# A decoder layer in one kernel: in the cross-attention the output product of a tile is queued one tile later, two normalisations move to ScalarE, and the parts of the gate move one step

## The chip, the cores and the metric

One core of a Trainium2 chip runs the kernel. Its engines have queues of their own and meet only at semaphores: TensorE (PE: matrix products into PSUM, and transposes, which are products with the identity), VectorE (DVE), ScalarE (ACT), GpSimd (POOL) and SyncE (SP, which here only issues DMAs). The metric is the device time of one launch in microseconds (us).

## The reference, cut to what matters

`x` is 2 x 1024 tokens of 256 values, all in float32; the context has 154 rows for each of the two sequences.

```python
x = x + _L0_attn_ref(_layernorm(x), ...)     # a Mamba2 block and an MLP, with residuals of their own
x = x + _L0_xattn_ref(_layernorm(x), ctx_1024, ctx_1024, Wq, bq, Wk, bk, Wv, bv, Wo, bo, masks)
x = x + _L0_ffn_ref(_layernorm(x), Wg, Wup, bup, Wdown, bdown)

# cross-attention, 16 heads of 16
scores = jnp.einsum('bqhd,bkhd->bhqk', q, k) / 4      # masked entries are set to the smallest float
attn = softmax(scores); ctx = attn @ v; return ctx @ Wo.T + bo
# FFN: 12 experts of 1024, three of them for each token
topw, sel = top_k(x @ Wg, 3); cw = softmax(topw) scattered to 12 experts
y = sum over experts of cw * (gelu(x @ Wup + bup) @ Wdown + bdown)
```

Both normalisations that the change touches are `(x - mean) / std` without weights: that of a token ahead of the query product, and that of the gate, whose result is also the row that the FFN works on.

## The kernel before

The 2048 tokens are 16 tiles of 128 (NT), four tiles are a group (TG), so there are four groups (NG). The kernel runs the Mamba part, the MLP, the cross-attention and the FFN one after the other. `X` holds the residual of all tokens in SBUF.

**The attention** goes through the groups g = 0 to 3, each in 16 steps u: step u works on four of the 16 heads of tile u // 4. Every engine has a function `att_group(g, following, gated)` that writes out its order by hand; `following` is the next group (none behind group 3) and `gated` the group before (none for group 0), whose gate is computed beside this group. One step passes these engines:

- TensorE `att_scores_pair` (L1624): the scores of two steps, in PSUM banks 2 to 5, four steps ahead. A pair may start when VectorE has emptied the banks of the pair before.
- VectorE `att_scores` (L775): adds the mask into SBUF (L786), then the maxima of each head (L791).
- GpSimd `att_shift`: subtracts the maxima (L1328). ScalarE `att_exp` (L1161): the exponential.
- TensorE `att_weights` (L1639): transposes the weights into PSUM (L1646); ScalarE copies them out (L1183); TensorE `att_values` of the step before (L1656): product with the values and a column of ones, into PSUM bank 1, a quarter of it each step.
- After each fourth step VectorE `att_normalise` (L793): divides by the sums (L797, L799) into `cx`. The values of the next tile go to the same bank and wait for that. TensorE `att_context` (L1660) turns `cx`, ScalarE `att_turn` (L1204) copies it to `cxT`, TensorE `att_output` (L1674) multiplies by Wo (L1678), and VectorE `att_output` (L801) adds it to `X` (L806) and takes the statistics (L810) for the gate. Of `cx` and `cxT` there is one buffer each, so the next turn waits for the addition before.

Before the change TensorE does the turn at the end of steps 5, 9 and 13 and the output product at the end of steps 6, 10 and 14; VectorE adds it in steps 7, 11 and 15. The last tile of a group follows behind step 15.

**For the next group**, VectorE writes the four normalised tiles `nrm` in steps 1 and 2 (`att_norm`, L585), TensorE turns them in steps 4 and 8 (`att_turn`, through PSUM bank 0), ScalarE copies them to `nT`, and behind the weights of step 11 comes the query product (`att_query`, L1617), which uses banks 2 and 3.

**For the group before**, the gate: ScalarE `gate_std` in step 0; VectorE `gate_rows` (L697) writes the normalised rows `rowx` in step 0 (a copy of token numbers, L703, and four instructions, L705); TensorE turns them at the end of step 2 and the begin of step 3 (`gate_turn`, L1574), each copied by ScalarE (`gate_turned`), and computes the logits (`gate_logits`, L1585) at the end of step 3. VectorE follows: `gate_top` in step 4 (top values and their numbers), `gate_select` in step 5, `gate_weights` in step 6. TensorE `gate_slots` (L1592) in step 7 counts the tokens of each expert; VectorE `gate_slots` (L759) in step 8 makes positions of it (L764, L767) and then row numbers (L768 to L772). GpSimd scatters the rows to a DRAM buffer `slots`, 12 indirect DMAs (L1337), two behind each subtraction from step 13 on; turns, logits, contexts and output products share PSUM bank 0.

**Group 3** has no next group. In it VectorE computes `early_table` (L840) ahead of step 9: from the counts of groups 0 to 2 it chooses four experts. SP waits for the table (L325), issues the weights of two experts (`load_expert`, L282, 1 MB and 1 MB each), and then, when the scatters of group 2 have landed, reads FFN tile 0 from `slots` (`read_early(0)`, L331). TensorE's `turn_tile(0)` (L1687) waits for that read; it stands ahead of the last context of group 3 and of the first FFN products (L1697). VectorE's `take_rows` (L815) copies the turned tile. The FFN then runs tile by tile; GpSimd adds its results to the output in DRAM. The gate of group 3 itself is computed beside the first FFN tiles.

## Time and profile before

| what | value |
|---|---|
| median of three timed runs | 1183.1 us (1182.35 to 1183.68) |
| the profiled execution | 1187.98 us |
| its span, first to last instruction | 1186.2 us |
| TensorE busy, share of the span | 1002.1 us, 84% |
| VectorE, ScalarE, GpSimd busy | 538.3, 431.0, 333.7 us |
| attention, group 1 (535 to 597 us): busy PE, DVE, ACT, POOL | 50.2, 45.5, 26.7, 33.4 of 62 us |
| attention, group 3 (657 to 717 us): the same | 45.8, 39.4, 22.5, 28.6 of 60 us |
| mean granted TensorE clock, whole span | 0.947 |

Times are counted from the first instruction. A busy TensorE is not TensorE at its peak, since matrix products are pipelined: a row of the timeline gives a start and a modelled duration, and the next product may start before it ends. "Idle before" is the time that the engine stood still ahead of an instruction, and the name behind the arrow is what it waited for.

### The profile page before, as it was taken

The numbers are of one execution on the slowest core, as the hardware profiler recorded it, in microseconds if no ns is written. First come the engines' busy times: TensorE is split into PE (matmuls) and PEld (weight loads), VectorE is DVE, ScalarE is ACT, GpSimd is POOL, SyncE is SP. The second block draws the span as 40 slices with busy tenths as digits, with TensorE's granted clock in tenths as the row PEclk, the third lists the DMA queues.
The fourth block names the chain that finished last, engine by engine and source line by source line (L and its number), as shares of the span: only waits on it lengthen the run. The fifth ranks groups of instructions, "written<-read, shape, count | busy, mean of one in ns | idle before, by whom it ended". The sixth has DMA issues, their size and how long they took to land.

```text
span 1186.2 us, 18832 instructions
## 1 busy us (share of the span) xinstructions
PE 1002.1 (84%) x5692; PEld 777.2 (66%) x5693; DVE 538.3 (45%) x1290; ACT 431.0 (36%) x892; POOL 333.7 (28%) x272
## 2 busy tenths in 40 slices
PE   0897888878859999697879776869999999899995
PEld 0455454453546666576667565768888889798995
DVE  6765767657762332767786672511111111111111
ACT  1432524326312322454444333323333333333331
POOL 0150431413400100543656542332122112111221
PEclk9988998889989999898999988979999999999998
DMA  9100000000000000000111133666444444644221
GB/s 324 31 1 0 0 0 0 0 0 0 0 0 1 0 1 0 1 1 19 42 33 39 46 135 105 179 181 185 108 114 112 107 112 112 182 111 107 41 39 24
DMA packets 58153, 73.94 MB, mean 62 GB/s; under 512 B 7040, under 2 KB 51584, under 8 KB 58112
## 3 DMA queue, kind: packets, MB, share of 16 engines
q1 hardware_dynamic: 46256, 57.95, 15.6%
q0 software_dynamic: 10224, 13.83, 6.8%
q10 hardware_dynamic: 1632, 1.65, 0.5%
q8 instruction: 21, 0.34, 0.1%
q14 instruction: 20, 0.16, 0.0%
HBM read 53.92 MB, written 19.49 MB: 62 GB/s over the span
## 4 chain that ended last, share of the span: by engine, by line
PE 50%; DVE 19%; DMA 13%; issue 10%; POOL 4%; ACT 2%; DVEq 1%; POOLq 0%; SPq 0%; ACTq 0%
PE ps L1708 10%; DMA out_x<-scr 10%; PE ps L1697 9%; PE ps L1549 5%; PE ps L1557 5%; DVE reg L478 5%; PE ps L1656 3%; DVE scr L786 2%; PE ps L1505 2%; DMA scr<-slots 2%; PE ps L1490 2%; POOL slots L1337 2%; PE ps L1646 1%; PE ps L1423 1%; PE ps L1635 1%
## 5 line engine op out<-in xcount | busy, mean ns | idle before, releaser
L1226 ACT ACTIVATE reg<-ps,bup 128x128 f32<-128x128 f32 x440 | 161.8, 368 | 270.7 <-PE ps L1697 241.2
L1708 PE MATMUL ps<-r,reg 128*128 128x256 f32 x880 | 213.1, 386 | 11.9 <-DVE scr L835 11.7
L1697 PEld LDWEIGHTS ps<-scr,r 128*128 128x128 f32 x1760 | 207.6, 194 | 6.4 <-issue 3.1
L1697 PE MATMUL ps<-scr,r 128*128 128x128 f32 x1760 | 209.0, 277 | 1.7 <-issue 1.4
L1373 POOL DMA_INDIRECT out_x<-scr x55 | 85.7, 1558 | 342.7 <-DVE scr L835 236.5
L1708 PEld LDWEIGHTS ps<-r,reg 128*128 128x128 f32 x880 | 161.1, 193 | 31.5 <-DVE scr L835 13.4
L815 DVE COPY scr<-ps 128x256 f32<-128x256 f32 x56 | 23.8, 424 | 209.4 <-PE ps L1687 209.4
L1328 POOL TENSOR_TENSOR scr<-scr,smx 128x616 f32<-128x616 f32 x64 | 79.0, 1234 | 110.7 <-DVE smx L791 110.4
L1656 PE MATMUL ps<-reg,scr 128*128 128x128 f32 x640 | 86.5, 286 | 13.3 <-DVE scr L799 13.2
L1656 PEld LDWEIGHTS ps<-reg,scr 128*128 128x128 f32 x640 | 81.1, 202 | 17.2 <-issue 13.0
L832 DVE TENSOR_TENSOR scr<-ps,bdn 128x256 f32<-128x256 f32 x55 | 23.4, 425 | 128.7 <-POOLq L1377 88.7
L1183 ACT ACTIVATE scr<-ps 128x640 f32<-128x640 f32 x64 | 45.0, 703 | 84.4 <-PE ps L1646 84.4
L478 DVE SCALAR_TENSOR_TENSOR reg<-reg,colv 128x512 f32<-128x512 f32 (+1 forms) x72 | 63.8, 922 | 7.7 <-ACT reg L1049 6.6
L1549 PE MATMUL ps<-nT,r 128*128 128x512 f32 x128 | 57.9, 612 | 11.1 <-DVE rowv L674 11.1
L1282 POOL TENSOR_TENSOR scr<-consts,s_a 128x1024 f32<-128x1024 f32 x16 | 34.1, 2143 | 117.1 <-DVE s_a L514 117.1
L786 DVE TENSOR_TENSOR scr<-ps,mk 128x616 f32<-128x616 f32 x64 | 50.7, 792 | 21.3 <-PE ps L1635 12.0
L1557 PE MATMUL ps<-r,reg 128*128 128x256 f32 x256 | 56.7, 379 | 0.0
L1128 ACT ACTIVATE reg<-ps,colv 128x512 f32<-128x512 f32 x32 | 22.0, 687 | 91.8 <-PE ps L1549 91.8
L791 DVE TENSOR_REDUCE smx<-scr 128x4 f32<-128x616 f32 x64 | 50.9, 795 | 9.7 <-DVE scr L786 0.7
L1337 POOL DMA_INDIRECT slots<-scr x48 | 47.5, 989 | 25.7 <-DMA out_x<-scr 13.8
L1646 PE MATMUL ps<-consts,scr 128*128 128x128 f32 x320 | 50.6, 292 | 4.4 <-ACT scr L1183 4.4
L1557 PEld LDWEIGHTS ps<-r,reg 128*128 128x128 f32 x256 | 48.2, 190 | 8.1 <-issue 1.9
(248 smaller groups left out, 1361.4 us busy)
## 6 DMA issues: line engine op xcount, KB each, us to landing
r<-in_Wup SPq DMA_DIRECT2D x16, 1024.0 KB, 5.8
r<-in_Wdown SPq DMA_DIRECT2D x16, 1024.0 KB, 8.4
scr<-slots SPq DMA_DIRECT2D x56, 134.5 KB, 2.1
X<-in_x SPq DMA_DIRECT2D x4, 512.0 KB, 6.3
out_x<-X SPq DMA_DIRECT2D x4, 512.0 KB, 3.0
bdn<-in_bdown SPq DMA_DIRECT2D x16, 128.0 KB, 8.2
slots<-scr SPq DMA_DIRECT2D x6, 269.0 KB, 7.8
slots<-scr ACTq DMA_DIRECT2D x6, 269.0 KB, 7.5
```

The source lines that it names most:

```text
L478: ins = STT(xbc[0:pp, k, :], pre[0:pp, k, w:w + GW], tap(k, w), xbc[0:pp, k, :], ALU.mult, ALU.add)
L786: TT(sc[s][:, :, 0:S2], ps[:, 2 + 2 * half:4 + 2 * half, :].rearrange("p c (h n) -> p (c h) n", h=2)[:, :, 0:S2], mk[:, :].unsqueeze(1).to ...
L1226: A(eT[:, m, :], bank(2 + m % 4, TW), ACT.Gelu, bias=bup[s][:, m:m + 1]).then_inc(S["d_gel"], 1)
L1328: TT(sc[s][:, :, 0:S2], sc[s][:, :, 0:S2], over(smx[s][:, :], S2), ALU.subtract).then_inc(S["c_sub"], 1)
L1337: pool.indirect_dma_start(slots, bass.IndirectOffsetOnAxis(ap=posk[:, 3 * j + r:3 * j + r + 1], axis=0), rowx[:, j, :], None).then_inc(row ...
L1373: pool.indirect_dma_start(t["out"], bass.IndirectOffsetOnAxis(ap=ytok[:, r:r + 1], axis=0), ysc[:, r, :], None, compute_op=ALU.add).then_i ...
L1549: ins = mm(bank(2 + m % 4), wfc[:, k, m * P:(m + 1) * P], nT[:, k, :], start=(k == 0), stop=(k == KB - 1))
L1557: ins = mm(ps[:, 6 + j % 2, 0:D], gT[:, m, j * P:(j + 1) * P], wproj[:, m, :], start=(m == 0), stop=(m == FB - 1))
L1646: ins = pe.transpose(ps[:, 6 + kc // 4, (kc % 4) * P:(kc % 4 + 1) * P], pr[s][:, kc, :], ident)
L1656: ins = mm(ps[:, 1, q * P:(q + 1) * P], pT[s][:, kc, :], vone[:, g // GPB, kc, q, :, :].rearrange("p h n -> p (h n)"), start=(kc == 0), st ...
L1697: ins = mm(bank(2 + m % 4, TW), wup[s][:, c, m * P:(m + 1) * P], xT[:, c, :], start=(c == 0), stop=(c == KB - 1))
L1708: ins = mm(ps[:, 6 + r, 0:D], eT[:, m, r * P:(r + 1) * P], wdn[s][:, m, :], start=(m == 0), stop=(m == HB - 1))
```

## The change

It has four parts, all within the attention.

1. **Output product put off.** TensorE's `att_output` of a tile moves from the end of step 6, 10, 14 to the weights of step 9 and 13 (tiles 0, 1) and 15 (tile 2), ahead of the value product of that step. VectorE's addition moves with it: for tiles 0 and 1 behind the normalisation and ahead of the mask addition of steps 9 and 13, for tile 2 to the end of step 15.
2. **ScalarE normalises.** With `gnb` = -mean/std and `anb` (the same for the next group's tiles), each one small VectorE instruction, ScalarE writes the gate's rows in step 1 (groups 0 to 2) and the next group's tiles in steps 2 and 3 (groups 1 to 3). VectorE keeps a copy of the token numbers and `gnb` in step 0.
3. **Gate one step later.** Turns, logits, `gate_top`, `gate_select`, `gate_weights` and TensorE's `gate_slots` move one step on; VectorE's `gate_slots` is cut in two: `gate_positions` at the begin of step 9, the row numbers behind the scores of step 9. The next group's turns move from steps 4 and 8 to steps 6 and 7.
4. **The early table** moves from ahead of step 9 to behind the scores of step 11.

The gate of group 3, beside the FFN, keeps its rows on VectorE.

```diff
+gnb = cut(TG)
+anb = cut(NT)
 gst = cut(TG * 6).rearrange("p (j n) -> p j n", j=TG)
...
                 dve.wait_ge(S["c_std"], 1 + 1)
+                dve.sem_inc(dve_pad, 1)
+                STT(anb[:, 0:NT - TG], mean[:, 0:NT - TG], -1.0, rstd[:, 0:NT - TG], ALU.mult, ALU.mult).then_inc(S["a_nb"], 1)
...
+    def gate_shift(gg):
+        dve.wait_ge(S["d_std"], gg + 1 + 1)
+        dve.wait_ge(S["rows_gone"], gg + 1)
+        dve.sem_inc(dve_pad, 1)
+        c(dve.tensor_copy(rowx[:, :, D], tokid[:, ds(TG * gg, TG)]))
+        STT(gnb, gmean, -1.0, grstd, ALU.mult, ALU.mult).then_inc(S["d_nb"], 1)
     def gate_top(gg):
...
-    def gate_slots(gg):
-        dve.wait_ge(S["cw_ready"], gg + 1 + 1)
+    def gate_positions(gg):
         dve.wait_ge(S["pos_ps"], gg + 1 + 1)
...
         TT(run, run, ps[:, 0, TG * E:(TG + 1) * E], ALU.add).then_inc(S["pos_taken"], 1)
+    def gate_slots(gg):
+        dve.wait_ge(S["cw_ready"], gg + 1 + 1)
+        f()
         c(TT(pick, oh, pos.unsqueeze(2).to_broadcast([P, TG, 3, E]), ALU.mult))
...
         for u in range(16):
-            if u == 9 and following is None:
-                early_table()
+            if gated is not None and u == 9:
+                gate_positions(gated)
             if u % 4 == 1 and u > 4:
                 att_normalise(g, u // 4 - 1)
-            if gated is not None:
-                if u == 4:
-                    gate_top(gated)
-                if u == 8:
-                    gate_slots(gated)
-            if u % 4 == 3 and u > 4:
-                att_output(g, u // 4 - 1)
+            if u % 4 == 1 and u > 8:
+                att_output(g, u // 4 - 2)
+            if gated is not None and u == 5:
+                gate_top(gated)
             if u < 12:
...
                 att_scores(following, u - 12)
-            if following is not None and u in (1, 2):
-                att_norm(following, 2 * u - 2)
-                att_norm(following, 2 * u - 1)
+            if u == 15:
+                att_output(g, TG - 2)
+            if u == 11 and following is None:
+                early_table()
             if gated is not None:
                 if u == 0:
-                    gate_rows(gated)
-                if u == 5:
+                    gate_shift(gated)
+                if u == 6:
                     gate_select(gated)
-                if u == 6:
+                if u == 7:
                     gate_weights(gated)
+                if u == 9:
+                    gate_slots(gated)
         att_normalise(g, TG - 1)
...
     dve.wait_ge(S["c_std"], 2 + 1)
+    dve.sem_inc(dve_pad, 1)
+    STT(anb[:, NT - TG:], mean[:, NT - TG:], -1.0, rstd[:, NT - TG:], ALU.mult, ALU.mult).then_inc(S["a_nb"], 1)
     restart()
...
     gate_weights(NG - 1)
+    gate_positions(NG - 1)
     gate_slots(NG - 1)
...
+    def gate_rows(gg):
+        act.wait_ge(S["d_nb"], gg + 1 + 1)
+        for j in range(TG):
+            ins = A(rowx[:, j, 0:D], X[:, TG * gg + j, :], ACT.Identity, bias=gnb[:, j:j + 1], scale=grstd[:, j:j + 1])
+        ins.then_inc(S["d_n"], 1)
+    def att_norm(g, j):
+        i = TG * g + j
+        if j == 0:
+            act.wait_ge(S["a_nb"], (2 if g == NG - 1 else 1) + 1)
+            act.wait_ge(S["c_nT_ps"], KB * g + 1)
+        ins = A(nrm[:, j, :], X[:, i, :], ACT.Identity, bias=anb[:, i:i + 1], scale=rstd[:, i:i + 1])
+        if j == TG - 1:
+            ins.then_inc(S["c_n"], 1)
     def gate_exp(gg):
...
                 gate_std(gated)
-            if u == 3 and gated is not None:
+            if u == 4 and gated is not None:
                 gate_turned(gated, 1)
...
                 att_exp(following, u - 14)
-            if u == 2 and gated is not None:
+            if u == 1 and gated is not None:
+                gate_rows(gated)
+            if u in (2, 3) and following is not None:
+                att_norm(following, 2 * u - 4)
+                att_norm(following, 2 * u - 3)
+            if u == 3 and gated is not None:
                 gate_turned(gated, 0)
-            if u == 4 and gated is not None:
+            if u == 5 and gated is not None:
                 gate_exp(gated)
-            if u in (4, 8) and following is not None:
-                att_turned(following, u // 4 - 1)
+            if u in (6, 7) and following is not None:
+                att_turned(following, u - 6)
         att_turn(g, TG - 1)
...
-    def att_turn(g, k, gated=None):
+    def att_turn(g, k):
         pe.wait_ge(S["c_n"], g + 1 + 1)
-        if gated is not None:
-            pe.wait_ge(S["d_lg" if k == 0 else "pos_taken"], gated + 1 + 1)
-        elif k == 1:
-            pe.wait_ge(S["c_nT" if g == 0 else "c_out"], 1 + 1)
+        if k == 1:
+            pe.wait_ge(S["c_nT"], KB * g + 1 + 1)
+        elif g > 0:
+            pe.wait_ge(S["cxT_ready"], TG * (g - 1) + 1 + 1)
         for j in range(TG):
...
-    def att_context(g, j, following, gated):
+    def att_context(g, j):
         i = TG * g + j
-        if gated is not None and j == 1:
-            pe.wait_ge(S["pos_taken"], gated + 1 + 1)
-        if following is not None and j < KB:
-            pe.wait_ge(S["c_nT"], KB * following + j + 1 + 1)
         pe.wait_ge(S["cx_ready"], i + 1 + 1)
...
                 att_scores_pair(following, u - 12)
-            if gated is not None and u == 3:
+            if gated is not None and u == 4:
                 gate_turn(gated, 1)
...
                 att_query(following)
+            if u == 9 and gated is not None:
+                pe.wait_ge(S["pos_taken"], gated + 1 + 1)
+            if u % 4 == 1 and u > 8:
+                att_output(g, u // 4 - 2)
+            if u == 15:
+                att_output(g, TG - 2)
             if u > 0:
...
-                if u == 2:
+                if u == 3:
                     gate_turn(gated, 0)
-                if u == 3:
+                if u == 4:
                     gate_logits(gated)
-                if u == 7:
-                    pe.wait_ge(S["c_out"], TG * g + 1 + 1)
+            if u % 4 == 1 and u > 4:
+                if u == 5 and gated is not None:
+                    pe.wait_ge(S["d_lg"], gated + 1 + 1)
+                att_context(g, u // 4 - 1)
+            if following is not None and u in (6, 7):
+                att_turn(following, u - 6)
+            if u == 8:
+                if following is not None:
+                    pe.wait_ge(S["c_nT"], KB * following + KB + 1)
+                else:
+                    pe.wait_ge(S["cxT_ready"], TG * g + 1 + 1)
+                if gated is not None:
                     gate_slots(gated)
-            if following is not None and u == 4:
-                att_turn(following, 0, gated)
-            if following is not None and u == 8:
-                att_turn(following, 1, gated)
-            if u % 4 == 1 and u > 4:
-                att_context(g, u // 4 - 1, following, gated)
-            if u % 4 == 2 and u > 4:
-                att_output(g, u // 4 - 1)
         att_values(g, 15)
...
             turn_tile(0)
-        att_context(g, TG - 1, following, gated)
+        att_context(g, TG - 1)
         if following is None:
...
         att_output(g, TG - 1)
```

## Rows read from the trace of the kernel before

**Rows 1.** Waits of PE from 480 to 850 us: total, times, longest

```profile
PE ps L1635 <- DVE scr L786: 17.2, 10, 3.3
PE ps L1656 <- DVE scr L799: 13.2, 10, 5.0
```

**Rows 2.** Timeline of PE: start, duration, what, idle before it and its releaser

```profile
496.73 0.80 PE L1635 MATMUL ps<-kbd,scr 32*128 32x308 f32 x8 [1.32 <-DVE scr L786]
...
535.16 0.80 PE L1635 MATMUL ps<-kbd,scr 32*128 32x308 f32 x8
...
597.55 0.80 PE L1635 MATMUL ps<-kbd,scr 32*128 32x308 f32 x8
...
605.09 0.80 PE L1635 MATMUL ps<-kbd,scr 32*128 32x308 f32 x8 [3.30 <-DVE scr L786]
...
606.42 1.28 PE L1656 MATMUL ps<-reg,scr 128*128 128x128 f32 x10
...
611.37 2.05 PE L1589 MATMUL ps<-wg,nT 128*128 128x128 f32 x16 [0.17 <-ACT nT L1153]
...
621.95 1.03 PE L1678 MATMUL ps<-wo,scr 128*128 128x256 f32 x4
...
627.40 1.41 PE L1635 MATMUL ps<-kbd,scr 32*128 32x308 f32 x8 [0.21 <-DVE scr L786]
...
657.48 0.80 PE L1635 MATMUL ps<-kbd,scr 32*128 32x308 f32 x8
```

**Rows 3.** Timeline of DVE, group 2, from the gate's rows to its positions

```profile
601.65 2.68 DVE L705 TENSOR_SCALAR scr<-X,scr 128x256 f32<-128x256 f32 x4
...
613.57 0.21 DVE L712 COPY scr<-ps 128x48 f32<-128x48 f32 x1 [1.22 <-PE ps L1589]
...
617.14 0.25 DVE L797 RECIPROCAL rsum<-ps 128x16 f32<-128x16 f32 x1
...
625.66 0.41 DVE L806 TENSOR_TENSOR X<-X,ps 128x256 f32<-128x256 f32 x1
...
628.44 0.17 DVE L767 TENSOR_TENSOR scr<-scr,ps 128x12 f32<-128x12 f32 x1
```

**Rows 4.** Timeline of POOL, group 2, the first subtraction

```profile
601.74 1.39 POOL L1328 TENSOR_TENSOR scr<-scr,smx 128x616 f32<-128x616 f32 x1 [3.42 <-DVE smx L791]
```

**Rows 5.** Timeline of ACT, group 2: three copies out of PSUM

```profile
616.44 0.60 ACT L1149 ACTIVATE nT<-ps 128x512 f32<-128x512 f32 x1
...
619.61 0.38 ACT L1206 ACTIVATE scr<-ps 128x256 f32<-128x256 f32 x1 [1.92 <-PE ps L1671]
...
640.35 0.69 ACT L1159 ACTIVATE scr<-ps,qbias 128x512 f32<-128x512 f32 x1 [1.02 <-PE ps L1621]
```

**Rows 6.** Timeline of DVE, group 3: first and last of the early table, maximum 15

```profile
693.88 1.21 DVE L846 SCALAR_TENSOR_TENSOR scr<-scr,iota 128x12 f32<-128x12 f32 x1
...
697.67 0.17 DVE L874 CAST scr<-scr 128x8 int32<-128x8 f32 x1
...
707.39 0.80 DVE L791 TENSOR_REDUCE smx<-scr 128x4 f32<-128x616 f32 x1
```

**Rows 7.** Timeline of POOL, group 3: subtraction 13, the last scatter

```profile
700.23 1.21 POOL L1328 TENSOR_TENSOR scr<-scr,smx 128x616 f32<-128x616 f32 x1 [5.17 <-DVE smx L791]
...
718.64 0.97 POOL L1337 DMA_INDIRECT slots<-scr  x1 [0.30 <-issue]
```

**Rows 8.** Timeline of SP's queue: first load of weights, read of tile 0

```profile
698.82 0.41 SPq L282 DMA_DIRECT2D r<-in_Wup  x1
...
722.02 0.34 SPq L331 DMA_DIRECT2D scr<-slots  x1
```

**Rows 9.** Timeline of PE: tile 0 of the FFN is turned

```profile
724.23 0.69 PE L1687 MATMUL ps<-consts,scr 128*128 128x128 f32 x2 [7.57 <-DMA scr<-slots]
```

**Rows 10.** Windows: busy per engine, granted clock, DMA share, GB/s

```profile
715.00:717.00 2.00, 1.66 (x15) 1.47 (x14) 0.19 (x1) 0.16 (x1) 1.69 (x2) 1.00 0.79 275
717.00:719.00 2.00, 0.00 (x0) 0.00 (x0) 0.49 (x2) 0.00 (x0) 1.39 (x3) 1.00 0.30 99
```

More of the change, by code:

```diff
@@ L239, in build @@
                      "k_flat v_flat kv_ready c_var c_n c_sc cx_ready c_out c_max "
-                     "d_var d_n d_lg d_shift sel_ready pos_taken pos_ready cw_ready cnt_ready early_ready tab_ready xT_ready meta_ready y_sum y_ready aneg_in").split()
+                     "d_var d_n d_lg d_shift sel_ready pos_taken pos_ready cw_ready cnt_ready early_ready d_nb a_nb tab_ready xT_ready meta_ready y_sum y_ready aneg_in").split()
         pe_names = ("nT_ps dt_ps x_ps z_ps c_ps xT_ps bg_ps seg_ps off_ps st_ps y_ps yT_ps op_ps "
```

## The prediction

> **What bounds the kernel now.** I read the page's strip first, then the waits of TensorE in the attention stretch, then the timelines of TensorE, VectorE, ScalarE and GpSimd beside each other for one group, and last the chain behind the attention. The changed lines run from about 488 to 724 us. There TensorE always has work, and what it loses are short waits. The largest two sums are for VectorE: the score pair waits for the mask addition L786 (17.2 us), the value product waits for the normalised context L799 (13.2 us) [rows 1]. TensorE's order is fixed, so each such wait moves all that follows, and the marks to follow are the first score pairs of the groups: 535.16, 597.55 and 657.48. Group 1 took 62.4 us, group 2 59.9 [rows 2]. Group 3 ends otherwise: TensorE has run out of work and waits 7.6 us for the rows of FFN tile 0 [rows 9], which come by GpSimd's scatters [rows 7], SP's read [rows 8] and two experts' weights ahead of it. Behind that the FFN follows tile 0 step by step, so I carry a gain up to tile 0 to the end in full.
>
> **Start of a gated group.** I count from the group's first score pair (597.55 = 0). The next pair stands at 7.54 after a wait of 3.30 [rows 2], since VectorE writes the gate's rows between two mask additions: four instructions in 2.68 us [rows 3]. These go to ScalarE. In their place stand a copy and a product of 4 elements (`gnb`). The product issues at about 601.65, GpSimd's subtraction L1328 begins at 601.74 [rows 3, 4]. A 12-element instruction of the same kind that came behind such a beginning took 1.21 us [rows 6]; one that comes ahead should take under 0.2. I take "ahead", because L705's first instruction started at the same place, 0.09 us before GpSimd [rows 3, 4]; the other end costs 1.2 us a group. So the second pair comes at 5.3 (6.5). The Trainium skill (SBUF — State Buffer, "SBUF: two separate sides") has the same as a rule: GpSimd and a VectorE instruction with two SBUF inputs exclude each other for a whole instruction, and the one that starts first wins. By it the row's 0.09 us decides, and the sum is the same or 1.2 us a group worse.
>
> **What ScalarE gets.** Its copy of 256 columns takes 0.38 us; of 512 columns a plain copy takes 0.60 and one with a bias column 0.69 [rows 5], so a column operand is worth 0.09. A normalisation carries two of them: 0.38 + 2 x 0.09 = 0.56 us, some 0.47 back to back. Four gate rows are 1.9 us, in the time in which TensorE still waits for the second pair: free, with a bound of 1.2 us if VectorE's product is late. The four tiles of the next group (two in step 2, two in step 3) are another 1.9 us; they stand ahead of the copy of the gate's first turn, and the second turn waits for that copy: 1.35 us by my walk, bounds 0.5 and 2.5. The Trainium skill (ScalarE: Activation LUTs, "Rules for kernel authors") says to put add and multiply on VectorE, and undisturbed VectorE would indeed be the faster engine here. That is a rival below.
> From 5.3 on TensorE does three weight-and-value steps (1.7 us each; a pair and a weights product 605.09 to 606.42, values 1.28 of which 1.1 before the next begins), two score pairs (0.75 each), two turns (0.45 each, an estimate from the weights product's five transposes), the logits (2.05) and waits 1.35 + 0.25, plus 0.3 of refill: logits end at 16.7 [rows 2]. Before they ended at 15.87, but the pair and the weight-and-value step that are now ahead of them (2.45 us) stood behind.
>
> **From the logits to the positions** VectorE is busy without a break: 613.57 to 628.61, 15.0 us [rows 3]. Out of this stretch goes the normalisation (0.25 + 0.42), now done while the logits run, and an output addition (0.41) with its statistics (about as much) [rows 3], now behind the positions; I add 0.3 for two waits on score pairs. 13.7 us: the positions are taken at 30.5 (31.1 before). TensorE waits some 1.4 us there, because its put-off output product is queued behind the positions; behind it the values, the next context and the next pair.
>
> **Output product put off.** In front of the values of the next tile it covers their wait for the normalisation (13.2 us in ten places before [rows 1]) with about 0.9 us of work [rows 2]. On VectorE the output addition then stands ahead of the mask addition: product 1.03 + addition 0.42 + statistics 0.4 + mask addition 0.8 + hand-overs 0.4 = 3.05 us until the next pair may start, where TensorE needs 2.3 for product, values and context. That is a new wait of about 0.7, less 0.15 of overlap: 0.55, twice a group. From the positions to the next group's first pair it was 28.9 us: minus 2.8 (work that is now ahead), minus 1.6 (a spell at half clock at its front, where a pair took 1.41 instead of 0.80 [rows 2]), plus 0.9 (one output product that was done), plus 0.6 (waits) = 26.0. The waits at the group's end for its last context stay.
> A gated group is thus 30.5 + 26.0 = 56.5, and I take 57.0: 5.4 and 2.9 us less for groups 1 and 2. [...] I take off 1.1 each (bounds 0 and 2.7): **4.3 and 1.8 us**.
>
> **Group 0** has no gate. It loses its wait of 1.32 us behind two normalised tiles on VectorE [rows 2] and about 0.8 of waits for L799, and gets twice 0.55: **1.0 us**. The new products `anb` stand once each ahead of the normalised tiles and the first mask addition: **minus 0.3**.
>
> **Group 3** is decided by a transfer. Counting from 657.48, the positions come at 29.6 (no next group's turns), the 13th maximum 3.6 later, GpSimd's subtraction 13 at 33.3 instead of 42.75 [rows 7], mostly because the early table (its second instruction at 693.88, its last to 697.84 [rows 6]) no longer stands ahead of the normalisation. The slots are ready at 35.0; subtractions and scatters took 18.2 us from the end of subtraction 13 to 719.61 [rows 7], so they end at 53. Landing and issue (719.61 to 722.02) and the read itself (722.02 to 724.23) add 4.6 [rows 7 to 9]: tile 0 at 57.7, against 66.75. But the table also starts the load of two experts' weights. It is moved behind score tile 15, whose maximum I put at 38.2 (before it ended at 50.7 [rows 6]): ready at 42.4, first load 1.0 later (697.84 to 698.82), and these loads kept the DMA engines busy until about 716.5, 17.7 us after the first issue [rows 6, 8, 10]. They end at 61.1, and the read is queued behind them on SP. Tile 0 at 62.0: **4.7 us**; bounds 2 (the read takes long behind the loads) and 9.0 (they don't hold it).
>
> **Sum.** 1.0 + 4.3 + 1.8 + 4.7 - 0.3 = 11.5 us. The profiled execution took 1187.98 us (span 1186.2): 1176.5. The median of the timed runs is 1183.1, 4.9 us less, and the FFN part behind is the same, so I take the same 11.5 off: **1171.6 us**. The bounds of the terms, not all bad at once: 5 to 20 us.
>
> **Rivals.**
> 1. *The read isn't held by the weights, and no half-clock spell is left.* For: TensorE's largest waits go. Against: the same SP queue. Group 3 gains 9.0, groups 1 and 2 two more: 1165.
> 2. *The wait only moves.* `gnb` is caught by GpSimd (1.2 us in three groups; group 3 has some cover), the turns wait longer for ScalarE: groups give 3.0, 0.6 and 3.5 beside 0.7: 7.8 us, 1175.3.
> 3. *ScalarE is the wrong engine.* Its rows and tiles (3.8 us in groups 1 and 2, 1.9 in the others) land on the path in full, through the waits for the turned tiles: 11.4 us back, so nothing is left: 1183. Against: its idle time is longest just there (the copies of weights wait for TensorE). By the Trainium skill's rule named above (ScalarE: Activation LUTs, "Rules for kernel authors") the time would come out here.
> 4. *Slower: VectorE becomes the pacemaker of the put-off product.* Place: steps 9 and 13 of each group, eight in all. If VectorE reaches the normalisation only when TensorE has done the output product, values and pair wait one after the other: 2.8 us a place instead of the 0.55 counted, 18 us more: 1189.6. It decides from about 2.25 a place (1.7 x 8 = 13.6). For: at step 9 VectorE is already last in my walk. Against: at step 13 and in group 0 it has nothing else to do.
>
> **How the numbers follow.** Forecast 0.49, rival 1 0.14, rival 2 0.20, rival 3 0.09, rival 4 0.08. 0.2% (2.4 us) is what a measurement of this kernel can tell from no change. Faster: 0.49 + 0.14 + 0.20 = 0.83; same 0.09; slower 0.08. The range leaves out rivals 3 and 4: 1161 (below rival 1 for its own spread) to 1180.
>
> **What would show it.** Right: no wait near 3.3 us for L786 at a group's second pair, about 1.1 in its place; gaps of some 0.5 at the pairs of steps 10 and 14; the value products nearly without waits for L799; tile 0 landing just as the second expert's weights end. Wrong: `gnb` over 1 us; TensorE waiting over 2 us for ScalarE's rows or turns; the groups longer than 60 us; tile 0's read landing within 2.2 us of its issue in spite of the loads.

## The result, and the profile after

The changed kernel takes **1170.97 us** (median of 4, 1170.49 to 1173.33) against 1183.39 us before (median of 4, 1182.35 to 1188.24): ratio 0.9891, 95% interval 0.9861 to 0.9921, 12.4 us less. The head of the page after, busy time and share of the span:

```profile
span 1169.5 us, 18849 instructions
...
PE 995.2 (85%) x5692; PEld 773.2 (66%) x5693; DVE 529.4 (45%) x1271; ACT 442.7 (38%) x916; POOL 331.2 (28%) x272
```

The waits of TensorE from 480 to 850 us (total, times, longest), which answer to [rows 1]:

```profile
PE ps L1671 <- DVE scr L801: 15.4, 17, 2.5
PE ps L1718 <- DMA scr<-slots: 11.8, 3, 10.7
...
PE ps L1692 <- DVE scr L814: 5.3, 2, 5.0
...
PE ps L1709 <- DVE scr L778: 4.2, 3, 1.4
...
PE ps L1620 <- ACT nT L1171: 1.9, 2, 1.2
```

L1671 is the score pair and L801 the mask addition: 17 mostly short waits where there were 10 longer ones. The value product L1692 waits for the normalised context L814 only twice instead of ten times; the wait of 5.0 us that is left is in group 3, behind the early table. A new line is the put-off output product L1709, which waits 1.4 us for the positions L778 in each gated group. The timeline of TensorE answers to [rows 2] and [rows 9]:

```profile
533.08 0.80 PE L1671 MATMUL ps<-kbd,scr 32*128 32x308 f32 x8
...
538.10 0.80 PE L1671 MATMUL ps<-kbd,scr 32*128 32x308 f32 x8 [0.79 <-DVE scr L801]
...
588.79 0.80 PE L1671 MATMUL ps<-kbd,scr 32*128 32x308 f32 x8
...
594.96 0.80 PE L1671 MATMUL ps<-kbd,scr 32*128 32x308 f32 x8 [1.94 <-DVE scr L801]
595.69 1.33 PE L1682 MATMUL ps<-consts,scr 128*128 128x128 f32 x5
596.82 2.34 PE L1692 MATMUL ps<-reg,scr 128*128 128x128 f32 x10
...
620.96 1.13 PE L1709 MATMUL ps<-wo,scr 128*128 128x256 f32 x4 [1.41 <-DVE scr L778]
...
623.95 0.80 PE L1671 MATMUL ps<-kbd,scr 32*128 32x308 f32 x8 [0.53 <-DVE scr L801]
...
646.70 0.80 PE L1671 MATMUL ps<-kbd,scr 32*128 32x308 f32 x8
...
652.53 0.80 PE L1671 MATMUL ps<-kbd,scr 32*128 32x308 f32 x8 [1.60 <-DVE scr L801]
...
710.84 0.69 PE L1718 MATMUL ps<-consts,scr 128*128 128x128 f32 x2 [10.68 <-DMA scr<-slots]
```

Group 1 took 55.71 us (before 62.39), group 2 57.91 (59.93), and from group 3's first pair to tile 0 it was 64.14 (66.75). With group 0 the stretch from the first score pair (475.68) to tile 0 is 235.16 us; before it was 247.54 (476.69 to 724.23). The difference, 12.4 us, is as large as the whole timed difference. The two profiled executions differ by more (1186.2 and 1169.5 us of span), but the rest lies in code that was not changed.

**Idle time and clock.** Three kernels, groups 1 and 2, by windows: length, busy time of TensorE (matrix products, then weight loads), VectorE, ScalarE and GpSimd with the number of instructions, granted clock, DMA share, GB/s. The third stands below, under "ScalarE alone". First the kernel before:

```profile
535.16:597.55 62.39, 50.59 (x377) 41.05 (x377) 45.47 (x101) 26.74 (x45) 33.93 (x32) 0.95 0.10 34
597.55:657.48 59.93, 49.58 (x377) 40.20 (x377) 45.40 (x101) 26.75 (x45) 34.37 (x33) 0.97 0.11 37
```

Then the changed kernel:

```profile
533.08:588.79 55.71, 47.46 (x378) 38.93 (x377) 41.50 (x94) 30.59 (x53) 31.90 (x30) 1.00 0.10 35
588.79:646.70 57.91, 49.06 (x378) 40.52 (x377) 42.27 (x94) 30.75 (x53) 33.98 (x33) 0.97 0.11 39
```

TensorE does the same instructions in all of them, so its busy time shows the clock, and length less busy time is idle. A spell at half clock is a stretch in which its instructions take nearly twice as long, the 1.2 GHz level instead of the 2.4 GHz level. Of the 6.7 us that group 1 lost, 3.5 are idle time (11.8 to 8.25) and 3.1 are busy time: the granted clock is 1.00, and no instruction runs at the 1.2 GHz level. Group 2 lost 1.5 us of idle time and only 0.5 of busy time. A half-clock spell is still there, right behind the wait of 1.94 us (weights 1.33 us instead of 0.77, values 2.34 instead of 1.28, in the timeline above).

**Why the second pair waits 1.94 us.** VectorE of the changed kernel, around the start of group 2 and in the early table of group 3:

```profile
590.00 1.32 DVE L411 TENSOR_TENSOR la<-scr 128x4 f32<-128x4 f32 x1
...
594.04 0.16 DVE L719 SCALAR_TENSOR_TENSOR scr<-scr 128x4 f32<-128x4 f32 x1
...
684.70 1.16 DVE L859 TENSOR_TENSOR scr<-scr,rowv 128x12 f32<-128x12 f32 x1
...
687.65 1.89 DVE L878 TENSOR_TENSOR scr<-scr 128x8 f32<-128x8 f32 x1
```

GpSimd at the same places, and its last scatter:

```profile
590.07 1.22 POOL L1366 TENSOR_TENSOR scr<-scr,smx 128x616 f32<-128x616 f32 x1
594.14 1.21 POOL L1366 TENSOR_TENSOR scr<-scr,smx 128x616 f32<-128x616 f32 x1 [2.85 <-DVE smx L806]
...
698.60 0.97 POOL L1375 DMA_INDIRECT slots<-scr  x1 [0.30 <-issue]
```

`gnb` (594.04) starts 0.10 us ahead of GpSimd's subtraction and takes 0.16 us. The first instruction of the moments (590.00), on 4 elements, ends when the subtraction at 590.07 ends: 1.32 us. The subtraction comes there because the scatters come late: they still stand behind subtraction 13, but the first of them now waits 1.01 us for the row numbers, begins 19.6 us ahead of the next group's first pair (569.23; before 21.3), and GpSimd works without a gap from there until 591.3.

### The profile page after: what moved, and what is told of

Its sections match the earlier page's. It is cut to its first block, busy times and chain, and to the rows that moved or that the text cites. A ratio compares the mean times of both kernels' runs of the same rounds, so it can differ in the third digit from the quotient of the medians.

```text
span 1169.5 us, 18849 instructions
## 1 busy us (share of the span) xinstructions
PE 995.2 (85%) x5692; PEld 773.2 (66%) x5693; DVE 529.4 (45%) x1271; ACT 442.7 (38%) x916; POOL 331.2 (28%) x272
## 4 chain that ended last, share of the span: by engine, by line
PE 51%; DVE 17%; DMA 14%; issue 9%; POOL 4%; ACT 3%; DVEq 1%; SPq 0%; POOLq 0%; ACTq 0%
DMA out_x<-scr 10%; PE ps L1739 10%; PE ps L1728 8%; PE ps L1587 5%; PE ps L1595 5%; DVE reg L480 5%; PE ps L1692 3%; DMA scr<-slots 2%; PE ps L1543 2%; POOL slots L1375 2%; DVE scr L801 2%; PE ps L1682 2%; PE ps L1528 2%; PE ps L1506 1%; PE ps L1671 1%
## 5 line engine op out<-in xcount | busy, mean ns | idle before, releaser
L1692 PE MATMUL ps<-reg,scr 128*128 128x128 f32 x640 | 84.4, 282 | 5.3 <-DVE scr L814 5.3
L1692 PEld LDWEIGHTS ps<-reg,scr 128*128 128x128 f32 x640 | 80.3, 198 | 7.9 <-issue 7.3
L801 DVE TENSOR_TENSOR scr<-ps,mk 128x616 f32<-128x616 f32 x64 | 50.8, 794 | 17.5 <-issue 11.2
L806 DVE TENSOR_REDUCE smx<-scr 128x4 f32<-128x616 f32 x64 | 50.9, 795 | 9.7 <-DVE scr L801 0.7
```

Source lines behind the costliest of these rows:

```text
L801: TT(sc[s][:, :, 0:S2], ps[:, 2 + 2 * half:4 + 2 * half, :].rearrange("p c (h n) -> p (c h) n", h=2)[:, :, 0:S2], mk[:, :].unsqueeze(1).to ...
L1692: ins = mm(ps[:, 1, q * P:(q + 1) * P], pT[s][:, kc, :], vone[:, g // GPB, kc, q, :, :].rearrange("p h n -> p (h n)"), start=(kc == 0), st ...
```

## The experiments

Each experiment was timed in five rounds beside the kernel before (medians there 1182.8 to 1184.7 us). "Stretch" is the time from group 0's first score pair to tile 0, from the timeline of TensorE in one profiled execution.

| kernel | stretch, us | median, us | ratio, 95% interval |
|---|---|---|---|
| before | 247.54 | 1183.4 | |
| changed | 235.16 | 1171.0 | 0.9891 (0.9861 to 0.9921) |
| put-off alone | 248.64 | 1183.0 | 0.9989 (0.9974 to 1.0004) |
| ScalarE alone | 236.90 | 1172.3 | 0.9896 (0.9871 to 0.9922) |
| rows alone | 238.10 | 1173.4 | 0.9903 (0.9881 to 0.9926) |
| table alone | 249.64 | 1188.2 | 1.0031 (1.0014 to 1.0048) |
| changed, table back | 232.41 | 1168.7 | 0.9872 (0.985 to 0.9894) |
| changed, second load late | 232.44 | 1166.6 | 0.9843 (0.982 to 0.9866) |
| changed, mask first | 232.72 | 1168.4 | 0.987 (0.9848 to 0.9892) |
| mask first + load late | **228.69** | **1162.9** | 0.9826 (0.9803 to 0.985) |
| the same + values ahead | 236.88 | 1174.6 | 0.9923 (0.9899 to 0.9947) |
| changed, moments later | 246.09 | 1181.8 | 0.9976 (0.9961 to 0.999) |
| mask first + load late + moments later | 236.36 | 1173.8 | 0.9912 (0.9892 to 0.9931) |
| mask first + load late + scatters later | 235.00 | 1171.4 | 0.9883 (0.9867 to 0.9899) |

Median less stretch is 934 to 939 us in every line. So what any of these edits did, it did between those two marks, to within these 5 us.

### The parts one by one

**ScalarE alone**: the kernel before with rows and tiles moved to ScalarE, `gnb` and `anb`, nothing else.

```diff
                     if gated is not None:
                         if u == 0:
-                            gate_rows(gated)
+                            gate_shift(gated)
...
+                    if u == 1 and gated is not None:
+                        gate_rows(gated)
...
+                    if u in (2, 3) and following is not None:
+                        att_norm(following, 2 * u - 4)
+                        att_norm(following, 2 * u - 3)
```

> The kernel before with ScalarE's rows and tiles alone (gnb and anb with them); output product, gate steps and table stay where they were. My theory (VectorE's 2.7 us of rows between two mask additions set the begin of a gated group): the second pair of groups 1 to 3 comes 2 to 2.5 us earlier, the logits about 2.5 us earlier, group 0 loses 1.3: 8 to 10 us less, about 1174 us. Rival (ScalarE is the wrong engine, its 2 us of rows and 2 us of tiles land on the path through the turned tiles): within 2 us of before.

It came out at 1172.3 us: nearly all of the gain, somewhat more than the 8 to 10 us that I expected. The second pair stands 5.0 us behind the first in all three gated groups. Its windows, as above:

```profile
532.83:590.73 57.90, 50.89 (x377) 41.78 (x376) 40.06 (x94) 30.69 (x53) 33.36 (x32) 0.94 0.10 36
590.73:648.76 58.03, 50.91 (x377) 41.73 (x376) 39.92 (x94) 30.69 (x53) 33.95 (x33) 0.94 0.11 39
```

Its idle time is 7.0 and 7.1 us, less than the changed kernel's 8.25 and 8.85. What it lacks is the clock: 50.9 us busy at 0.94, with a spell behind the waits of 1.05 us for L811 and 1.49 us for the output addition. The put-off product and the later positions add idle time in group 1 and take the spell away there. With the early table back (below) they are together worth 4.5 us of the stretch (236.90 to 232.41), 2.2 in group 1 and 2.3 in group 3; no run has the later gate without the put-off product, so which of the two it is stays open.

**Rows alone**: the same, but the tiles stay on VectorE (the edit is shown against "ScalarE alone"; the two calls on ScalarE are gone).

```diff
+                    if following is not None and u in (1, 2):
+                        att_norm(following, 2 * u - 2)
+                        att_norm(following, 2 * u - 1)
```

> The kernel before, with only the gate's rows on ScalarE; the normalised tiles stay on VectorE between its mask additions. Theory (both pieces stand ahead of mask additions that TensorE waits for; without the rows the second pair comes 2.5 us sooner in three groups and the tiles' 1.9 us then hold the pair of step 4 in two of them): about 7 us of the 11 us, 1176 us (1173 to 1180). Rival (the rows are the whole gain): 1172.3 us. Second rival (the wait only moves to the tiles): 1183 us.

1173.4 us: the first rival, though it is also the lower end of my range. The rows are nearly the whole gain. In VectorE's timeline the tiles still take their time between the mask additions,

```profile
539.03 1.65 DVE L592 TENSOR_SCALAR nrm<-X,mean,rstd 128x256 f32<-128x256 f32 x2
```

and the pair of step 4 does not wait for them:

```profile
538.23 0.80 PE L1666 MATMUL ps<-kbd,scr 32*128 32x308 f32 x8 [0.79 <-DVE scr L798]
...
546.50 0.80 PE L1666 MATMUL ps<-kbd,scr 32*128 32x308 f32 x8
```

VectorE's idle time ahead of group 1's logits pays: 1.19 us is left of the 4.26 that it has where the tiles are on ScalarE.

**Put-off alone**: the kernel before with the output product and addition put off, nothing else.

```diff
+                    if u % 4 == 1 and u > 8:
+                        att_output(g, u // 4 - 2)
...
-                    if u % 4 == 3 and u > 4:
-                        att_output(g, u // 4 - 1)
```

> The kernel before with the put-off output product alone: the product of tiles 0 and 1 moves to steps 9 and 13 of TensorE, that of tile 2 to step 15, VectorE's additions with them; rows, tiles, gate and table stay where they were. My theory (the product covers the normalisation and costs 0.5 us at the pair behind it): three waits of about 1.5 us of the slot counts L1597 for the addition go, some 4.6 us of waits for L799 go, eight waits of about 0.5 us for the mask addition come: 5 us less, about 1178.5 us. Rival (the wait only moves): within 1 us of before. Rival (VectorE becomes the pacemaker at steps 9 and 13, up to 2.8 us a place): 5 to 15 us more.

1183.0 us, no difference: my expectation of some 5 us was wrong and the rival right. TensorE in group 2:

```profile
601.86 1.41 PE L1637 MATMUL ps<-kbd,scr 32*128 32x308 f32 x8 [3.72 <-DVE scr L786]
...
625.89 0.80 PE L1637 MATMUL ps<-kbd,scr 32*128 32x308 f32 x8 [1.94 <-DVE scr L786]
```

The waits of 1.5 us that the slot counts had for the output addition are gone, but the pair behind them now waits 1.94 us for the mask addition (0.21 before, [rows 2]). VectorE is late at this place in either order of TensorE, and taking the rows off it doesn't change that by itself: in "ScalarE alone" the slot counts still wait 1.49 us for the output addition.

**Table alone**: the kernel before with the early table moved behind score tile 15.

```diff
-                    if u == 9 and following is None:
-                        early_table()
...
+                    if u == 11 and following is None:
+                        early_table()
```

> The kernel before with the early table alone moved behind the scores of step 11 of group 3. My theory (tile 0 is held by the weights of the second expert, whose load starts with the table): subtraction 13 and the scatters come 4 to 5 us earlier, but the table ends near 709 instead of 697.8, the loads end near 728, tile 0 is turned near 729 instead of 724: 4 to 6 us more, about 1188 us. Rival (tile 0 follows the scatters, the loads don't hold it): 4 to 5 us less, about 1179 us.

1188.2 us: a loss, as expected, though tile 0 comes 2.9 us later in its group (69.66 against 66.75) where I had expected some 5 us. SP's queue with the read of tile 0, and TensorE's turn of it:

```profile
718.75 0.34 SPq L331 DMA_DIRECT2D scr<-slots  x1
```

```profile
724.33 0.69 PE L1687 MATMUL ps<-consts,scr 128*128 128x128 f32 x2 [9.75 <-DMA scr<-slots]
```

The last scatter's instruction ended at 712.13, so its landing and the issue took 6.6 us, and from the read's issue to the turn it was 5.6 us. Before these were 2.4 and 2.2 us [rows 7 to 9]. The loads of two experts, begun later, now run beside both. SP was itself issuing these loads until 717.79 and shows no wait for the scatters, so the 6.6 us is an upper bound of the landing here.

**Changed, table back**: the changed kernel with the early table ahead of step 9's normalise.

```diff
+                    if u == 9 and following is None:
+                        dve.wait_ge(S["pos_taken"], gated + 1 + 1)
+                        dve.sem_inc(dve_pad, 1)
+                        early_table()
...
-                    if u == 11 and following is None:
-                        early_table()
```

> The changed kernel, with the early table back ahead of step 9's normalise (behind a wait for the positions). Theory (in the last group tile 0 is turned when the last scatter has landed among the expert loads and the read behind it has come; the table's place trades earlier loads against later scatters): loads begin some 8 us earlier, at about 37 us of the group, scatters end about 5 us later, at about 57 us, the read lands at about 63 us instead of 64.1, so about 1170 us (1168.5 to 1171.5). Rival (the move of the table is what shortened the last group): tile 0 later by 2.9 us or more, 1174 us. Second rival (the price that the move had by itself in the kernel before comes back whole): 3.5 us faster, 1167.5 us.

1168.7 us. That lies in the theory's range, but the theory had tile 0 come only 1 us sooner; the second rival (the price of the move comes back whole, 3.5 us) is nearer to the 4.0 us that the trace shows. SP's first load and read, GpSimd's last scatter and TensorE's turn of tile 0:

```profile
681.80 0.41 SPq L284 DMA_DIRECT2D r<-in_Wup  x1
...
705.97 0.34 SPq L333 DMA_DIRECT2D scr<-slots  x1
```

```profile
702.58 0.97 POOL L1377 DMA_INDIRECT slots<-scr  x1 [0.31 <-issue]
```

```profile
708.14 0.69 PE L1720 MATMUL ps<-consts,scr 128*128 128x128 f32 x2 [8.16 <-DMA scr<-slots]
```

Scatters end later in the group (at 55.6 instead of 52.9 us), yet landing takes 2.4 us and the read 2.2, and tile 0 comes at 60.1 us instead of 64.1. The timed intervals of this kernel and the changed one overlap; the trace's 4 us do the telling.

### What holds tile 0, and what the pairs wait for

**Second load late**: the changed kernel with the second expert's load behind tile 0's read on SP.

```diff
             load_early(0)
-            load_early(1)
             sp.wait_ge(rows_out, (NG - 1) * TG * 3 * 16)
             sp.wait_ge(spare_out, 16)
             read_early(0)
+            load_early(1)
```

> The changed kernel, but SP issues the second expert's weights behind the read of FFN tile 0 instead of ahead of it. My theory (these weights slow the last scatters, 6.9 us to landing instead of 2.5, and the read, 4.4 instead of 2.2): both go back to their undisturbed durations, tile 0 is turned near 704.5 instead of 710.8, nothing later waits for the second expert: 6 us less, about 1165 us. Rival (the first expert's load or the 12 scatters themselves make the landing slow): within 1.5 us of the changed kernel, 1171. Rival (the second expert is now late): a new wait of TensorE at its first product, 1171 or more.

1166.6 us: the theory holds for the read, the first rival's mechanism for the landing. The read took 2.2 us again (issued at 706.21, turned at 708.39). But from the last scatter's end (701.14) to the read's issue it was still 5.1 us, beside the first expert's load. SP had nothing else to do and waited 8.0 us for the scatters, so here it is the landing itself that is slow. The 12 scatters by themselves don't make it so: with the table back it took 2.4 us. Tile 0 comes at 60.9 us of the group, 3.2 sooner.

**Mask first**: VectorE's mask addition ahead of the put-off output addition at steps 9 and 13, alone and with the load late.

```diff
                    ALU.add).then_inc(S["c_sc"], 1)
+                if late is not None:
+                    att_output(*late)
                 dve.wait_ge(S["c_sc"], 16 * g + u + 1 + 1)
```

> The changed kernel, with VectorE's mask addition ahead of the put-off output addition at steps 9 and 13. Theory (TensorE's waits of 0.53 us at the pairs of steps 10 and 14 are the 0.86 us of output addition and statistics standing ahead of the mask addition): the seven waits of 0.53 us go, 3.7 us, so about 1167.3 us. Rival (the waits only move, as with the put-off output alone, and the group's length is set by VectorE): 1171 us, with the waits found again at a value product or at the next pair. A half-clock spell that comes or goes in one group would add or take 2 to 3.5 us beside either.

> The mask addition first at steps 9 and 13, and the second expert's loads behind the first tile's read. Theory (both gains lie in different stretches and add up): 1166.6 less 3.7, about 1163 us, tile 0 turned some 60 us after the last group's start. Rival (the mask order gains nothing): 1166.6 us.

1168.4 and 1162.9 us. The waits of 0.53 us at the pairs of steps 10 and 14 are gone in both traces. Some of it comes back at the next group's second pair (2.26 and 1.93 us instead of 1.94 and 1.60), so the first gave 2.6 us instead of 3.7. Both edits together are the best version of this study: 8 us below the changed kernel, with intervals that do not meet.

**Values ahead**: that version, with step 9's value products ahead of the wait for the positions.

```diff
+                    if u == 9 and gated is not None:
+                        att_values(g, u - 1)
+                        pe.wait_ge(S["pos_taken"], gated + 1 + 1)
                     if u % 4 == 1 and u > 8:
                         att_output(g, u // 4 - 2)
...
-                    if u > 0:
+                    if u > 0 and (u != 9 or gated is None):
                         att_values(g, u - 1)
```

> As the version with mask addition first and second load late, and in groups with a gate step 9's value products go ahead of the wait for the positions and of the put-off output. Theory (the wait of 1.41 us ahead of the output is covered by 1.1 us of value products, and 0.5 us of the copy to the turned weights comes to light ahead of them): some 0.6 us less in each of three groups, about 1161 us. Rival (the copy's time and the output addition, which comes later, give it back): 1163 us, no change against that version.

1174.6 us, 12 us more: neither. TensorE in group 2:

```profile
624.59 1.40 PE L1695 MATMUL ps<-reg,scr 128*128 128x128 f32 x10 [2.17 <-DVE scr L816]
...
628.39 0.66 PE L1705 MATMUL ps<-consts,scr 128*128 128x128 f32 x2 [0.68 <-DVE X L823]
628.98 1.41 PE L1674 MATMUL ps<-kbd,scr 32*128 32x308 f32 x8
```

I had overlooked that this tile's first value product writes over the context that VectorE normalises behind the positions: it waits 2.17 us for L816, and the output product then comes too late for the context behind it, which waits another 0.68 us. A spell at half clock follows (pair 1.41 us). Group 2 is 4.6 us longer than without the edit, 2.9 of them busy time (51.82 against 48.88).

**Moments later**: the changed kernel with the moments behind the next group's first mask addition and maxima, and `gnb` behind the second mask addition; then the same edit on the best version.

```diff
                         if u == 0:
+                            moments(0, TG, gst, gmean, gvar).then_inc(S["d_var"], 1)
+                        if u == 1:
                             gate_shift(gated)
...
                 f()
-                moments(0, TG, gst, gmean, gvar).then_inc(S["d_var"], 1)
+                if following is None:
+                    moments(0, TG, gst, gmean, gvar).then_inc(S["d_var"], 1)
```

> The changed kernel, with the moments of the group's rows moved behind VectorE's first mask addition and maxima of the next group, and the token numbers and shift behind the second mask addition. Theory (in the groups that follow scatters, the first instruction of the moments takes 1.32 and 0.98 us instead of 0.17 because GpSimd's last subtraction runs beside it, and this is what holds the second pair for 1.94 and 1.60 us): there the instruction takes about 0.17 us again, the second pair waits under 1 us in every group, 1.9 us less in all, and 1.6 us more where the half-clock spell behind the wait of 1.94 us goes: 1167.5 to 1169 us. Rival (the rows then come later and the turn for the gate waits instead): 1171 us.

> The version with mask addition first and second load late, and the moments moved as well. Theory: the second pair's waits of 2.29 and 1.96 us fall below 1 us, 2.4 us less, and 1.6 us more if the half-clock spell goes: 1159 to 1160.5 us against 1162.9 us. Rival (the waits move to the gate's turn): 1162.9 us.

1181.8 and 1173.8 us, some 11 us worse each. ScalarE and VectorE in the first of them:

```profile
597.94 0.20 ACT L1191 ACTIVATE scr<-scr 128x4 f32<-128x4 f32 x1 [4.54 <-DVE scr L419]
```

```profile
592.55 1.29 DVE L794 TENSOR_TENSOR mk<-qmask_i,kmask_i 128x154 f32<-128x154 f32 x1 [0.21 <-DVE scr L825]
...
595.54 0.16 DVE L411 TENSOR_TENSOR la<-scr 128x4 f32<-128x4 f32 x1
...
595.88 1.07 DVE L415 TENSOR_SCALAR scr<-la 128x4 f32<-128x4 f32 x1
```

The named instruction takes 0.16 us, as the theory said, but the next one with SBUF operands is held in its place (1.29 us instead of 0.32), and a later one of the moments meets the next subtraction (1.07). Worse, ScalarE waits 4.54 us for the variance, with the exponentials of step 2 queued behind. The edit could not decide the question, since it moved another engine's wait.

**Scatters later**: the best version, with the scatters begun one subtraction later in the groups that another follows, so that the last subtraction ends sooner.

```diff
-                    if gated is not None and 13 <= u < 19:
+                    first = 13 if following is None else 14
+                    if gated is not None and first <= u < first + 6:
...
-                        for n in (2 * (u - 13), 2 * (u - 13) + 1):
+                        for n in (2 * (u - first), 2 * (u - first) + 1):
```

> The version with mask addition first and second load late; in groups that another group follows, GpSimd's scatters begin one subtraction later, so that the group's last subtraction stands ahead of the last two scatters and ends some 2.3 us sooner, before VectorE's moments begin. Nothing on VectorE or ScalarE is moved. Theory (the subtraction running beside the moments costs 1.0 to 1.5 us ahead of the second pair in two groups): the first instruction of the moments takes about 0.17 us, the second pairs wait 1.0 to 1.3 us instead of 2.29 and 1.96 us, 2 us less, 1.6 us more if the half-clock spell of the third group goes: 1159.5 to 1161 us. Rival (the token numbers must wait for the last scatters, now later, and hold the same pair): 1162.9 us, no change against that version.

1171.4 us, 8.5 us worse. VectorE and TensorE in group 2:

```profile
588.75 0.17 DVE L411 TENSOR_TENSOR la<-scr 128x4 f32<-128x4 f32 x1
...
593.14 0.17 DVE L718 COPY scr<-tokid 128x4 f32<-128x4 f32 x1 [1.48 <-POOLq L1383]
593.21 1.18 DVE L719 SCALAR_TENSOR_TENSOR scr<-scr 128x4 f32<-128x4 f32 x1
```

```profile
595.16 1.41 PE L1675 MATMUL ps<-kbd,scr 32*128 32x308 f32 x8 [3.38 <-DVE scr L801]
```

The first half of the theory is shown: with the subtraction out of the way the moments' first instruction takes 0.17 us. The rival's price was higher than the gain: the token numbers wait 1.48 us for the last scatter to land, and behind that wait `gnb` falls beside the next subtraction, 1.18 us. The second pair waits 3.38 us, and a half-clock spell follows. In group 3 it waits 4.04 us; the two groups are 2.2 and 4.3 us longer than without the edit.

## Why the prediction came out

The sum was 11.5 us and 12.4 came. Its steps, one by one.

- **The rows go to ScalarE, and the second pair comes sooner: right.** Predicted at 5.3 us of the group; measured 5.0, 6.2 and 5.8. `gnb` ran ahead of GpSimd in 0.16 us, as chosen. The other end, `gnb` behind GpSimd's start, which I had priced at 1.2 us, came up in the last experiment with 1.18 us. The 0.9 and 0.5 us by which groups 2 and 3 are late come from a place that my walk left out: the moments, which now stand beside GpSimd's last subtraction, as its scatters come later.
- **ScalarE's prices: near.** The rows took 2.06 us and each two tiles 1.08, 4.2 us instead of 3.8:

```profile
594.42 2.06 ACT L1196 ACTIVATE scr<-X,scr 128x256 f32<-128x256 f32 x4
...
598.29 1.08 ACT L1204 ACTIVATE nrm<-X,scr,rstd 128x256 f32<-128x256 f32 x2
```

  The second turn waited 1.22 us in group 1 (1.35 predicted) and less in the others. Rival 3, the wrong engine, fell. Undisturbed, one such row took VectorE 0.41 us (the median of L705 before) and ScalarE 0.52; but beside GpSimd's subtraction VectorE had needed 2.68 us for the four [rows 3], so at this place ScalarE was not the slower one. The Trainium skill (ScalarE: Activation LUTs, "Rules for kernel authors") puts add and multiply on VectorE, as the faster engine per element; the undisturbed times agree, but in this kernel the rows' move to ScalarE alone gave 10 to 11 us.
- **Positions and put-off product: the walk right, its credit wrong.** TensorE's wait for the positions is 1.41 us (1.4 predicted), the new waits at steps 10 and 14 are 0.53 (0.55), and from the positions to the next group it is 25.7 us (26.0). But I counted the put-off product as a gain by its cover of the waits for L799, 13.2 us in all; 5.0 of these stood behind the early table in group 3, where it covers nothing. Alone it gives nothing; on top of the ScalarE part, with the later positions, what group 1 gets is no idle time but a half-clock spell less. Rival 4 fell with the 0.53 us: it had 2.8 us at these places.
- **Half-clock spells: mis-sized.** The sum takes 1.1 us off the gain of groups 1 and 2 for spells that remain. No run shows this term, and where a spell comes could not be read from the length of a wait: in the kernel before, the wait of 3.30 us at 605.09 had none behind it (values 1.28 us), while one stands at 627.40 behind waits of 1.49 and 0.21 us [rows 2]. In the changed kernel group 1 had none at all, and gained 6.7 us instead of 4.3; group 2 kept one and gained 2.0 (1.8 predicted). Kernels that are the same there gave 56.9 and 57.8 us for group 2 (second load late, table back), so about 1 us of this term is open from one execution to the next.
- **Group 0: not settled.** 1.07 us measured, 1.0 predicted, or 0.7 with the 0.3 for `anb`; but the same code took 58.96 and 58.78 us in those two kernels, where the changed kernel took 57.40 and the one before 58.47.
- **Group 3: the step that failed.** 4.7 us predicted, 2.6 measured. The beginning was right: subtraction 13 at 33.5 us (33.3), maximum 15 at 38.1 (38.2), scatters done at 52.9 (53). Then the early table took 6.1 us instead of 4.2, since two of its instructions took far longer than their like (1.16 and 1.89 us, shown above; the second ended just as GpSimd's subtraction did, 688.27 to 689.50), so loads began at 45.3 us instead of 43.4. SP's queue and the DMA windows show the rest:

```profile
692.03 0.41 SPq L284 DMA_DIRECT2D r<-in_Wup  x1
...
706.39 0.34 SPq L333 DMA_DIRECT2D scr<-slots  x1
```

```profile
708.00:710.00 2.00, 0.00 (x0) 0.00 (x0) 0.00 (x0) 0.00 (x0) 0.00 (x0) 0.50 0.64 190
710.00:712.00 2.00, 1.11 (x4) 0.71 (x4) 0.44 (x2) 0.01 (x1) 0.00 (x0) 0.50 0.01 4
```

  The DMA engines were busy until about 710, 63.3 us of the group where I had 61.1, and tile 0 came as the loads ended, which was the sign that I had named: of the 2.1 us that are missing, 1.9 are the table's.

  That the loads would hold tile 0 was right, the place only in part. The last scatter ended at 699.57, and landing and issue took 6.8 us where I had 2.4; the read took 4.4 us where I had 2.2. SP was itself issuing loads until 704.48 and waited only 1.0 us more for the scatters, so this trace alone does not part its queue from the landing; "Second load late" does, with 5.1 us of landing and issue beside one expert's load and a free SP.

  And I credited the table's move with the earlier tile 0. This is the step that was wrong and not only mis-sized. The runs show the opposite: with the table back tile 0 comes 4.0 us sooner (60.1 us of the group), and ScalarE alone, with the table in its old place, had already 62.4 us. The Trainium skill (DMA: Bandwidth & Descriptors, "Issuing engines are not separate DMA queues") says that transfers of all issuing engines run on the same 16 DMA engines and interleave; the landings agree, 2.4 us to the read's issue without loads beside them, 5.1 with one expert's.

So the total was near because two misses had opposite signs: group 1 by 2.4 us too little, group 3 by 2.1 too much. The mechanism of the rows was right; that the sum came within 1 us was luck.

## What to carry to other kernels

Take work off an engine at the one place where another waits behind it: the four rows in front of a mask addition were worth 10 to 11 us, the rearranged output product by itself nothing that could be measured. When a step moves, follow what it sets off: here the table's loads collided with the last scatters and the first read, and each shift of VectorE's or GpSimd's order put another small instruction beside a GpSimd operation. Test a plausible reordering before believing it: three of them, meant to remove about 2 us, cost 8 to 12.

## What the runs showed of the hardware

- A VectorE instruction on 4 elements took 0.98 to 1.32 us instead of 0.17 where it met a GpSimd subtraction. The Trainium skill's rule (SBUF — State Buffer, "SBUF: two separate sides") has it that of a VectorE instruction with two SBUF inputs and a GpSimd one whichever starts first has the shared ports for the whole instruction; the trace agrees for 594.04 against 594.14. At 590.00 against 590.07 the VectorE instruction was held although its record starts first, so by these two records 0.07 us ahead was not enough and 0.10 was. An instruction with one such input was held too: L415 at 595.88 in "Moments later", 1.07 us.
- A half-clock spell follows a wait of TensorE in these traces, but a wait's length does not tell whether one comes: the changed kernel's wait of 1.94 us at group 2's second pair was followed by one, the wait of 1.97 us at the same place with the second load late was not (weights 0.77, values 1.28 us behind it). The spell cost 1.6 us of busy time in the one (49.06 against 47.46) and 2.9 in the kernel with values ahead, so small edits move the time by more than the wait that they touch.
